# One block for the front of a two-layer Perceiver: loads issued from the first instruction on, and token tiles 1 to 3 normed inside the key-tile loop

## The edit

The load block and the norm block go. The loads are the first instructions of the cross stage's sync program, with `x` in two parts: token tile 0 first, tiles 1 to 3 behind the second context chunk. Tile 0 is normed ahead of the loop; tiles 1 to 3 are normed, transposed and evacuated through `psM` in loop turns 0 to 2, 13 to 15 and 26 to 28. In the setup, fp16 copies of weights and bias move from VectorE to ScalarE, the fill of `v`'s ones and the low half of the bias row to GpSimd, and one of tile 0's four query blocks to ScalarE. Context chunk 1 is split after the first pair of key tiles rather than before it. The normalisation of even batches moves three turns later, and the addition of beta to tiles 1 to 3 moves to turns 6, 19 and 32.

```diff
-        normed_at = lambda i: [b for b in range(B - 1) if weighed_at(KT * (b + 1) - 1) + 2 == i]
+        normed_at = lambda i: [b for b in range(B - 1) if weighed_at(KT * (b + 1) - 1) + (5, 2)[b % 2] == i]
...
-        def prefetch(sp):
+        def load_first(sp):
+            x = d["x"].rearrange("(a b) n d -> (b n) a d", b=2)
+            sp.dma_start(core.x[:, 0, :], x[:, 0, :]).then_inc(x_loaded[0], 16)
+            sp.dma_start(core.ident[:, :], d["c_ident"]).then_inc(ident_loaded, 16)
             sp.dma_start(wq[:, :, :], d["L0_xattn_Wq"].rearrange("(c p) n -> p c n", p=P)).then_inc(loaded, 16)
...
             load_chunk(sp, 0, 0)
-            sp.dma_start(headmask[:, :], d["c_headmask"]).then_inc(loaded, 16)
-            for k in range(1, NC):
+            sp.dma_start(headmask[:, :], d["c_headmask"]).then_inc(mask_loaded, 16)
+            load_chunk(sp, 0, 1)
+            sp.dma_start(core.x[:, 1:TT, :], x[:, 1:TT, :]).then_inc(x_loaded[1], 16)
+            for k in range(2, NC):
                 load_chunk(sp, 0, k)
...
-        norm(prefetch)
+        first = NextNorm(core, "n0")
...
# gpsimd
+                pool.memset(core.minus_half[:, :], -0.5)
+                first.root(pool, 0)
+                pool.memset(v[:, :, :, HD:VW], 1.0)
+                query_norm(0)
+                pool.wait_ge(cleared, 1)
+                pool.wait_ge(bias_hi, 1)
+                pool.wait_ge(query_root, 1)
+                pool.tensor_tensor(w5[96:97, :], bias[96:97, :], biash[96:97, :], ALU.subtract).then_inc(bias_lo, 1)
+                pool.wait_ge(bias_lo, 1)
                 split_loA(0, 0)
-                query_norm(0)
+                root(0)
                 split_loA(0, 1)
-                root(0)
...
+                    for t in at_query(i, -5):
+                        first.root(pool, t)
...
# tensor
+                def turn_first(t, guards):
+                    misc_free(guards)
+                    pe.wait_ge(first.normed[0], t + 1)
+                    for c in range(DC):
+                        ins = pe.transpose(psM[:, c * P:(c + 1) * P], core.y[:, t, c * P:(c + 1) * P], core.ident[:, :])
+                    ins.then_inc(misc.done(f"n{t}"), 1)
...
-                pe.wait_ge(loaded, 48)
+                pe.wait_ge(ident_loaded, 16)
+                turn_first(0, 0)
+                pe.wait_ge(made, 1)
+                pe.wait_ge(loaded, 32)
                 project_query(0, 0)
+                transpose_query(0, 0)
+                pe.wait_ge(bias_lo, 1)
                 pe.wait_ge(setup.sem, setup.at("w5"))
                 for g in pair(0):
                     project(g)
-                transpose_query(0, 0)
...
+                    for t in at_query(i, -3):
+                        turn_first(t, done)
...
# scalar
+                act.wait_ge(kv_loaded, 16 * 8)
+                act.activation(wAh[:, :], wA[:, :], ACT.Copy)
+                act.activation(wBh[:, :], wB[:, :], ACT.Copy).then_inc(w_hi, 1)
+                act.wait_ge(cleared, 1)
+                act.activation(w5[64:65, :], bias[64:65, :], ACT.Copy)
+                act.activation(biash[64:97, :], bias[64:97, :], ACT.Copy).then_inc(bias_hi, 1)
                 first_chunk(0)
-                first_chunk(1)
+                act.wait_ge(setup.sem, setup.at("masks"))
+                act.wait_ge(query.sem, query.at("qT_hi", 0))
+                for h in range(HQ):
+                    ins = act.activation(qb[:, 0:2, 0, 1, h, :], qTh[:, 1, :].rearrange("p (b n) -> p b n", n=N), ACT.Copy,
+                                         scale=blockmask[:, h:h + 1])
+                ins.then_inc(blocks_beside, 1)
                 for g in pair(0):
                     square(g)
                     key_hi(g)
+                first_chunk(1)
...
# vector
+                def take_first(t):
+                    dve.wait_ge(misc.sem, misc.at(f"n{t}"))
+                    dve.tensor_copy(core.yT[:, :, t * P:(t + 1) * P], psM.rearrange("p (c n) -> p c n", n=P))\
+                       .then_inc(misc_taken.done(f"n{t}"), 1)
...
-                dve.memset(v[:, :, :, HD:VW], 1.0)
-                dve.wait_ge(kv_loaded, 16 * 8)
-                dve.tensor_copy(wAh[:, :], wA[:, :])
-                dve.tensor_copy(wBh[:, :], wB[:, :])
-                dve.tensor_copy(biash[64:97, :], bias[64:97, :]).then_inc(setup.done("w_hi"), 1)
+                dve.wait_ge(x_loaded[0], 16)
+                first.moments(dve, 0)
+                dve.wait_ge(ident_loaded, 16)
+                dve.tensor_copy(core.ident16[:, :], core.ident[:, :])
+                first.scale(dve, 0)
+                take_first(0)
                 take_query(0)
                 sum_squares(0)
...
                 for g in pair(0):
                     add_squares(g)
                     key_lo(g)
                     take_value(g)
                 guard(0)
+                split_loB(0, 1)
...
+                    for t in at_query(i, -3):
+                        take_first(t)
...
+                    for t in at_query(i, -5):
+                        dve.wait_ge(x_loaded[1], 16)
+                        first.moments(dve, t)
+                    for t in at_query(i, -4):
+                        first.scale(dve, t)
                     if i == 4:
                         dve.wait_ge(rest_loaded, 48)
-                    if 4 <= i < 8:
-                        add_beta(i - 4)
+                        add_beta(0)
+                    for t in at_query(i, 1):
+                        add_beta(t)
```

More of the change, by code:

```diff
@@ L67, in wait_apart @@
     eng.sem_inc(spare, 1)
[L70 to L100, removed]
 REGION = 13 * 768
@@ L142, in clear_sems @@
         self.sems, self.kept = self.kept, []
[L145 to L161, removed]
 def stage_store(core):
@@ L171, in _ @@
             sp.wait_ge(stored, 16)
[L174 to L249, removed]
@@ L408, in load, with stage_l0_cross @@
                 .then_inc(self.qk_loaded if k < 2 else self.vg_loaded, 16)
-def stage_l0_cross(core, norm, coming, after):
+def stage_l0_cross(core, coming, after):
     nc, d = core.nc, core.dram
@@ L483, in stage_l0_cross @@
         at_out = lambda i, step: [t for t in OUT if OUT[t] + step == i]
-        normed_at = lambda i: [b for b in range(B - 1) if weighed_at(KT * (b + 1) - 1) + 2 == i]
+        normed_at = lambda i: [b for b in range(B - 1) if weighed_at(KT * (b + 1) - 1) + (5, 2)[b % 2] == i]
+        x_loaded, ident_loaded, mask_loaded = [sem("x_loaded0"), sem("x_loaded1")], sem("ident_loaded"), sem("mask_loaded")
         loaded, kv_loaded, rest_loaded = sem("loaded"), sem("kv_loaded"), sem("rest_loaded")
@@ L512, in prefetch @@
             sp.dma_start(bet[:, :], d["L0_xattn_ln_beta"].partition_broadcast(P)).then_inc(rest_loaded, 16)
-        norm(prefetch)
-        setup = Steps(sem("setup"), "w_hi w_lo bias_hi w5 masks")
-        cleared = sem("cleared")
+        first = NextNorm(core, "n0")
+        setup = Steps(sem("setup"), "w_lo w5 masks")
+        cleared, made, w_hi, bias_hi, bias_lo = sem("cleared"), sem("made"), sem("w_hi"), sem("bias_hi"), sem("bias_lo")
         query = Steps(sem("query"), "squares sums guarded qn qT_hi blocks")
-        query_root = sem("query_root")
-        misc = Steps(sem("misc_tensor"), "q0 T0 q1 T1 x0 q2 T2 y0 x1 q3 T3 y1 x2 y2 x3 y3")
+        query_root, blocks_beside = sem("query_root"), sem("blocks_beside")
+        misc = Steps(sem("misc_tensor"), "n0 q0 T0 n1 q1 T1 n2 x0 q2 T2 y0 n3 x1 q3 T3 y1 x2 y2 x3 y3")
         misc_taken = Steps(sem("misc_taken"), " ".join(misc.names))
@@ L557, in next_chunk @@
                     load_chunk(sp, b, k)
+                load_first(sp)
                 sp.wait_ge(wo_cleared, 1)
@@ L666, in score @@
                         pe.wait_ge(query.sem, query.at("blocks", g // (2 * KT)))
+                    if g == 0:
+                        pe.wait_ge(blocks_beside, 1)
                     for c in range(DC):
@@ L923, in take_next @@
                     ins.then_inc(misc_taken.done(f"y{t}"), 1)
+                dve.memset(core.ones[:, :], 1.0).then_inc(made, 1)
                 dve.memset(zeros[:, :], 0.0)
@@ L927, in _ @@
                 dve.memset(c5[CB:P, :], 1.0)
-                dve.memset(v[:, :, :, HD:VW], 1.0)
-                dve.wait_ge(kv_loaded, 16 * 8)
-                dve.tensor_copy(wAh[:, :], wA[:, :])
-                dve.tensor_copy(wBh[:, :], wB[:, :])
-                dve.tensor_copy(biash[64:97, :], bias[64:97, :]).then_inc(setup.done("w_hi"), 1)
+                dve.wait_ge(x_loaded[0], 16)
[4 more added lines that the diff above has]
+                take_first(0)
                 take_query(0)
                 sum_squares(0)
-                dve.wait_ge(setup.sem, setup.at("w_hi"))
+                dve.wait_ge(w_hi, 1)
                 dve.tensor_tensor(wAl[:, :], wA[:, :], wAh[:, :], ALU.subtract).then_inc(setup.done("w_lo"), 1)
-                dve.wait_ge(cleared, 1)
```

(16 more changed lines are left out.)

## The computation

```python
def _L0_xattn_ref(query, key, value, Wq, bq, Wk, bk, Wv, bv, Wo, bo, ln_gamma, ln_beta):
    Qp = query @ Wq + bq
    K = _l2norm(key @ Wk + bk)
    V = value @ Wv + bv
    Q = _l2norm(Qp)
    ...  # 16 heads of 16
    attn = jax.nn.softmax(jnp.einsum('bhqd,bhkd->bhqk', Q, K) * SCALE, axis=-1)
    out = jnp.einsum('bhqk,bhkd->bhqd', attn, V)
    ...
    x = out @ Wo + bo + Qp
    ...  # layer norm of x, times ln_gamma, plus ln_beta

x = x + _L0_xattn_ref(_layernorm(x), ctx_768, ctx_768, ...)
x = x + _L0_attn_ref(_layernorm(x), ...)
x = x + _L0_ffn_ref(_layernorm(x), ...)
x = x + _L1_xattn_ref(_layernorm(x), ctx_768, ...)
x = x + _L1_attn_ref(_layernorm(x), ...)
x = x + _L1_ffn_ref(_layernorm(x), ...)
```

## Where the time went without the edit

| what | value |
|---|---|
| time, median of 3 runs (lowest to highest) | 1639.87 us (1637.3 to 1641.36) |
| the profiled execution: its own time, its span | 1639.87 us, 1638.1 us |
| TensorE (PE) busy, whole span | 1416.4 us (86%) |
| VectorE (DVE) busy | 1021.4 us (62%) |
| ScalarE (ACT) busy | 788.3 us (48%) |
| GpSimd (POOL) busy | 270.6 us (17%) |
| mean granted TensorE clock | 0.941 |

### One profiled run, no edit

How to read it: one execution, slowest core, us unless ns; L and a number is a source line. 1 busy time by engine, 2 the same in 40 slices (tenths; PEclk the granted TensorE clock), 3 DMA queues, 4 the chain that set the end, 5 groups by cost and what they waited for, 6 DMA issues and landing times. The chain is left out here.

```text
span 1638.1 us, 40764 instructions
## 1 busy us (share of the span) xinstructions
PE 1416.4 (86%) x16750; PEld 1071.7 (65%) x16750; DVE 1021.4 (62%) x2388; ACT 788.3 (48%) x1501; POOL 270.6 (17%) x391
## 2 busy tenths in 40 slices
PE   2999899958877788699999999999999988975798
PEld 1888688844654773467677776767777535674697
DVE  4576567634667847766767676676753235667964
ACT  1676567634325525355555555555554234424621
POOL 1332223212221001021212112121200021301000
PEclk9999899977888998999999999999999999985999
DMA  2211412001125320000000010000000420035500
GB/s 84 80 58 42 146 48 62 9 5 31 27 91 171 107 84 19 14 18 16 18 16 18 16 33 7 28 18 16 2 1 8 148 52 14 14 103 148 174 2 15
DMA packets 55938, 80.26 MB, mean 49 GB/s; under 512 B 9304, under 2 KB 37404, under 8 KB 55756
## 3 DMA queue, kind: packets, MB, share of 16 engines
q1 hardware_dynamic: 55756, 77.65, 15.5%
HBM read 71.86 MB, written 0.52 MB: 44 GB/s over the span
## 5 line engine op out<-in xcount | busy, mean ns | idle before, releaser
L3000 ACT ACTIVATE y<-l1x_psS_loop 128x512 f32<-128x512 f32 (+1 forms) x208 | 124.2, 597 | 234.9 <-PE l1x_psS_loop L2949 227.2
L2963 PE MATMUL l1x_psO_loop<-l1x_ch,l1x_eh 128*128 128x193 f16 (+1 forms) x832 | 205.8, 247 | 0.0
L2967 PE MATMUL l1x_psO_loop<-l1x_ch,l1x_el 128*128 128x193 f16 (+1 forms) x832 | 205.8, 247 | 0.0
L2965 PE MATMUL l1x_psO_loop<-l1x_cl,l1x_eh 128*128 128x192 f16 (+1 forms) x832 | 205.1, 246 | 0.0
L3050 DVE TENSOR_TENSOR l1x_el<-y,l1x_eh 128x512 f16<-128x512 f32 (+1 forms) x208 | 141.0, 680 | 70.8 <-ACT l1x_eh L3001 68.5
L3043 DVE TENSOR_REDUCE l1x_tops<-l1x_psM_loop 128x4 f32<-128x512 f32 (+1 forms) x182 | 122.0, 670 | 95.2 <-PE l1x_psM_loop L2927 95.1
L2949 PE MATMUL l1x_psS_loop<-l1x_qAh,region 128*128 128x512 f16 (+1 forms) x416 | 125.6, 384 | 3.8 <-DVEq L3096 1.7
L3001 ACT ACTIVATE l1x_eh<-l1x_psS_loop 128x512 f16<-128x512 f32 (+1 forms) x208 | 123.0, 591 | 0.0
L787 ACT ACTIVATE l0x_e<-l0x_psS,l0x_rn 128x1024 f32<-128x1024 f32 x104 | 110.7, 1111 | 12.4 <-PE l0x_psS L671 10.1
L2927 PE MATMUL l1x_psM_loop<-region,l1x_qAh 128*128 128x128 f16 (+1 forms) x728 | 98.2, 217 | 17.0 <-DVE l1x_tops L3043 16.9
L2677 POOL TENSOR_SCALAR l1x_rstd<-l1x_aggr 128x1 f32<-128x1 f32 x91 | 31.4, 345 | 457.5 <-DVE l1x_aggr L2667 457.1
(11 more groups left out here) (517 smaller groups left out, 4030.0 us busy)
## 6 DMA issues: line engine op xcount, KB each, us to landing
region<-in_c_l_experts SPq DMA_DIRECT2D x32, 512.0 KB, 4.5
region<-in_c_l_experts SPq DMA_DIRECT2D x36, 384.0 KB, 3.9
region<-in_c_ctx SPq DMA_DIRECT2D x8, 672.0 KB, 4.4
l0x_cA<-in_c_ctxT SPq DMA_DIRECT2D x24, 192.0 KB, 2.5
l0x_cB<-in_c_ctxT SPq DMA_DIRECT2D x48, 96.0 KB, 2.5
region<-in_c_ctx SPq DMA_DIRECT2D x8, 576.0 KB, 4.1
l0x_cA<-in_c_ctxT SPq DMA_DIRECT2D x8, 256.0 KB, 2.8
l0x_cB<-in_c_ctxT SPq DMA_DIRECT2D x16, 128.0 KB, 3.3
```

What stands on the lines that cost most here:

```text
L2963: pe.matmul(psO[:, o:o + VW], eh[0:keys, e, cols], ch[0:keys, s, n, 0:VW], start=first, stop=False, skip_group_check=True)
L2965: pe.matmul(psO[:, o + 1:o + VW], eh[0:keys, e, cols], cl[0:keys, s, n, :], start=False, stop=False, skip_group_check=True)
L2967: ins = pe.matmul(psO[:, o:o + VW], el[0:keys, e, cols], ch[0:keys, s, n, 0:VW], start=False, stop=(n == KT - 1), skip_group_check=True)
L3000: act.activation(e32[0:keys, c, :], ps, ACT.Exp)
```

## Measured

New time over old: 0.9828, so faster.

The changed kernel takes 1611.57 us (median of 4 runs, 1608.9 to 1614.06) against 1640.1 us (median of 4, 1637.3 to 1641.36): ratio 0.9828, 95% interval 0.981 to 0.985, so 28.5 us won.

The account below looks back on a forecast made before the run. A chain of single instructions was taken to bound the first 41 us, TensorE the stage from there. 20 us won, less 3 and 0.6, gave about 16.5 us: from 1639.9 to 1623.5 us, range 1617 to 1629.

Parts of the forecast that it names:

- the forecast's sum: Whole kernel: 20 us won before the second pair's projection, less 3 for three tiles and 0.6 for the split, net about 16.5.
- The front: Start of the cross stage: without two block ends and three quarters of the norm, second pair projects near 20.7, not 40.9 us.
- weight loads asked for 3.6 us earlier: Start of the kernel: weight issues move up about 3.6 us, so the last bias lands near 9.5 us.
- The cost in the loop: Key-tile loop: three tiles' transposes and the wait on the shared PSUM half cost TensorE about 1 us per tile.
- The later split of context chunk 1: Behind the first pair of key tiles: splitting this chunk later costs perhaps 0.6 us, once.
- The strongest way to no gain: Loop: tiles' longer chains on VectorE delay evacuations and TensorE 5 to 6 us per tile, ending at 1640; within 0.3%: 0.04.

## Review

### Why the prediction was right in direction and too small

The kernel got faster for two reasons that do not depend on each other. The front became shorter: VectorE's guard of the key norms, an instruction that comes once in each turn of the key-tile loop, came 18.7 us earlier in the first turn (guard 0 of 52). And VectorE's normalisation of even batches, moved three turns later, no longer waits in the loop for denominators that come by DMA: that won 9.1 us at batch 2, and 0.6 us at batch 4, where it never waited but stood ahead of evacuations. The forecast had the first and not the second.

- *The step that failed: the forecast's sum, 20 - 3 - 0.6 us.* It priced a shorter front, transposes and norms in the loop and a later split of context chunk 1, and left one line of the diff without a term, the normalisation of even batches three turns later; so that line stood at nothing, without a reason. In the kernel before, VectorE waits 5.63 us at batch 2's reciprocal for a DMA, TensorE runs dry behind it, and the granted clock falls to 0.50; in all 9.1 us, more than the wait. With that line alone the kernel before went from 1639.2 to 1628.4 us; with the line undone the changed kernel went from 1611.6 to 1623.0 us. The latter is what the forecast's sum describes, and it gave 1623.5 us. That they agree to 0.5 us is partly luck: that kernel's profile shows 1.6 us lost in the second turn, at a granted clock of 0.71 in place of 1.00. The 5.63 us are VectorE's longest single wait in the loop, so a list of the waits had them.
- *The front, forecast at 20.2 us up to the second pair's projection.* Measured 18.9 us (40.94 to 22.02 us). The size was nearly right; one of its reasons was wrong. The forecast counted on weight loads asked for 3.6 us earlier. With those loads held back to 5.0 us, against 5.3 us in the kernel before, the first guard stayed at 22.32 us against 22.37: worth nothing, since the query projection waits for the evacuation of the normed tile, and what needs the weights later has slack. What counted, each tried by itself: the norm block's end behind load issues (the kernel before with twelve issues moved out of that block: 6.1 us), one normed tile in place of four ahead of the query projection (undone: 5.95 us at the first guard, 1.3 us of it from `x` arriving later in one piece), and the setup's layout over the engines with the query's transposes ahead of the first projections (undone: 6.3 us). The three make 18.4 of 18.7 us, though the first was taken from the kernel before and the others from the changed one, so that the sum is a fair account and not a proof.
- *The cost in the loop, forecast at 1 us for each of three tiles.* Right: the lead of the guards over the kernel before drops by 0.97, 0.98 and 0.97 us at the three places, and with all tiles in front the loop gave back 2.95 us. Net, norming one tile in front is worth 3.0 us at the loop's end: 5.95 won, 2.95 paid.
- *The later split of context chunk 1, forecast at 0.6 us.* TensorE did wait 1.02 us for GpSimd's low half of that chunk. The account does not show it: between the first two guards the gain rose by 0.8 us, at a granted clock of 1.00 there against 0.83 in the kernel before. That the clock did it is not shown by itself, but it is of the right size: with the same program in that interval and 0.71 in place of 1.00, as in the kernel with the moved line undone, it took 1.6 us longer.
- *Why that DMA was late.* The denominators were asked for behind 4 MB of the next stage's weights. Batch 4, with no such load ahead, asks for its own 3.0 us behind the start of VectorE's copy of the batch's results, and the issue of eight transfers of 16 KB takes 5.74 us; at batch 2 the first comes 6.4 us behind that copy, and the issue takes 11.08 us. That the weights alone make the difference was not tried. In the changed kernel the issue still took 9.82 us: the transfer is as late as before, only its reader comes later. The Trainium skill, page "DMA: Bandwidth & Descriptors", section "Queues, rings and completion order", says that one DMA engine takes the descriptors of a ring in order; these times agree with it, since the last weight load landed at about 179.1 us and VectorE could go on at 180.73 us.
- *The clock.* TensorE was busy 0.59 of 3 us in the dry stretch, then worked at a granted clock of 0.50 to 0.56, at or near its lower level of 1.2 GHz, up to about 192 us. Of the 9.1 us, 5.63 us are the wait, and 2.4 us came in the interval from guard 24 to guard 25, after VectorE had resumed (7.59 us against 5.21 in the changed kernel). The Trainium skill, page "TensorE: Matmul & The Clock Gate", section "What's actually happening", has the clock set by how busy the array has lately been; the rows agree in kind.
- *The sum redone.* 19.5 (the lead at guard 2) - 2.9 + 9.1 + 0.6 = 26.3 us at the loop's end; measured 26.2. The medians differ by 28.5 us, with an interval of about 24.6 to 31.8 us that takes in 26.2. The 2.3 us left are not put down to the change: the part behind the loop took from 1290.8 to 1298.0 us over the eight profiles of this study, for reasons that no run shows.
- *The strongest way to no gain*, evacuations held up by 5 to 6 us for each tile normed in the loop, did not come about: each cost 1.0 us.

### What to carry to other kernels

Give every line of a diff a term in the sum, and for a moved consumer look up how long it waits now and what it starves: here a 5.6 us wait of VectorE cost 9 us of the stage. Look at what the end of a block waits for: here it was load issues that only the next block needed, and moving them into that block's program won 6.1 us. In a front that is a chain, follow the chain before crediting earlier loads; here they had slack, and asking for them 3.4 us later cost nothing.

### What the runs showed of the hardware that was not expected

The issue of eight small transfers by the sync engine took 11.08 us behind 4 MB of pending loads, against 5.74 to 6.67 us at four other batches of the kernel before, and a single one of them 5.76 us: the issuing engine itself was held up, so what stood behind it in its program was late as well. And a pause that left TensorE busy 3.8 of 9 us was followed by about 8 us at a granted clock of 0.50 to 0.56.
